# Biases of the second expert layer: an addition on VectorE in place of a bf16 table on TensorE

## The edit

The bias table, its preparation and the two bias matmuls of a step are gone. Rows b1 and b2 are copied to all 128 partitions by DMA (b2b, b1b) ahead of the second expert loop. VectorE adds b1's row while it takes the first product out of PSUM, ScalarE's Gelu reads the sum from SBUF, and VectorE, no longer ScalarE, takes the second product out, adding b2's row. VectorE therefore reads each tile's expert index into registers, as TensorE did. The padding rows move to another place in SBUF.

```diff
-        bz = at("bz", total - 2 * BZ, [BZ], BF16)
-        bias_c = at("bias_c", S0, [NB1])
...
+        b1b = at("b1b", Z + 93184 + 49152, [EXPERTS * FF])
+        b2b = at("b2b", total - 8192, [EXPERTS * D])
...
         # SyncE, after the padding rows
-            sp.wait_ge(sem("bias_split"), 5)
-            sp.wait_ge(sem("bz_zeroed"), 1)
-            for first, width in ((0, FF), (FF, D)):
-                sp.dma_start(bias_rows[...], bias_p[...]).then_inc(sem("bias_rows_out"), 16)
-            sp.wait_ge(sem("bias_rows_out"), 32)
-            sp.dma_start(bz[0:3, :], bias_rows).then_inc(sem("bz_in"), 16)
...
         # SyncE, ahead of the second layer's tile loads
+            sp.dma_start(b2b[:], b2.rearrange("e d -> (e d)").partition_broadcast(P)).then_inc(sem("bias_in"), 16)
+            sp.wait_ge(sem("v_split"), 1)
+            sp.dma_start(b1b[:], b1.rearrange("e f -> (e f)").partition_broadcast(P)).then_inc(sem("bias_in"), 16)
...
         # VectorE's step, between the gl subtraction and destf
+                if l == 1 and 1 <= s <= SLOT_TILES:
+                    t = (c - 1) % 2
+                    w("h_ready1", s)
+                    if s >= 3:
+                        w("act_ready1", s - 2)
+                    nc.vector.tensor_tensor(b.s1[:, t, :], psum[:, 1 + t, :], b1b[:, bass.ds(expert(s - 1, dyn) * FF, FF)],
+                                            ALU.add).then_inc(sem("biased1"), 1)
+                if l == 1 and s >= 3:
+                    w("y_ready1", s - 2)
+                    o = (c - 3) % OUTS
+                    if s - 3 >= OUTS:
+                        count = 16 * ((s - 3) // OUTS) + slot_uses(l, o)
+                        v.wait_ge(sem(f"row_out_{o}"), count if dyn is None else dyn * 2 + count)
+                    nc.vector.tensor_tensor(b.yo[:, o, :], psum[:, 7, 0:D], b2b[:, bass.ds(expert(s - 3, dyn) * D, D)],
+                                            ALU.add).then_inc(sem("yo_ready1"), 1)
...
         # ScalarE's step
-                        w("h_ready1", s)
+                        w("biased1", s)
...
-                        nc.scalar.activation(b.act[:, t, :], psum[:, 1 + t, :], ACT.Gelu).then_inc(sem("act_ready1"), 1)
+                        nc.scalar.activation(b.act[:, t, :], b.s1[:, t, :], ACT.Gelu).then_inc(sem("act_ready1"), 1)
...
-                if s >= 3:
+                if l == 0 and s >= 3:
                     w(f"y_ready{l}", s - 2)
...
         # ScalarE, ahead of its first stack_unit
-            a.wait_ge(sem("bz_in"), 16)
...
         # TensorE's step
-                        w("silu_ready0" if l == 0 else "act_ready1", s - 2)
+                        w("silu_ready0" if l == 0 else "biased1", s - 2)
...
-                        if l == 1:
-                            nc.tensor.matmul(psum[:, bank + t, :], ones_b[:], bz[:, cols], start=True, stop=False)
...
-                    if l == 1:
-                        nc.tensor.matmul(psum[:, 7, 0:D], ones_b[:], bz[:, bass.ds(e * D + EXPERTS * FF, D)],
-                                         start=True, stop=False)
...
         # GpSimd, at the start
-            nc.gpsimd.memset(bz[:], 0.0).then_inc(sem("bz_zeroed"), 1)
-            g_.wait_ge(sem("bias_in"), 32)
-            e8 = slice(0, EXPERTS)
-            steps = [ ... ]      # five copies and subtractions that split the biases in three bf16 parts
```

More of the change, by code:

```diff
@@ L86, in program @@
     xs = [nc.dram_tensor(f"sorted_rows_{l}", (SLOT_TILES * P, ROW), F32).ap() for l in range(2)]
-    bias_rows = nc.dram_tensor("bias_rows", (3, EXPERTS * (FF + D)), BF16).ap()
     yc = [nc.dram_tensor(f"expert_rows_{l}", (TOPK * TOKENS, D), F32).ap() for l in range(2)]
@@ L115, in program @@
         mask_b = keep("mask_b", [P], BF16)
-        ones_b = keep("ones_b", [P], BF16)
         gate_wt = keep("gate_wt", [TOPK, TT])
@@ L166, in program @@
         lb = at("lb", Z + 81920 + 10240, [4 * D])
-        pad_rows = at("pad_rows", Z + 81920 + 12288, [ROW])
+        pad_rows = at("pad_rows", total - 1024, [ROW])
         class Routing:
@@ L223, in program @@
         vraw = at("vraw", Z + 93184 + 49152, [EXPERTS * FF])
-        BZ = EXPERTS * (FF + D)
-        bz = at("bz", total - 2 * BZ, [BZ], BF16)
-        NB1 = FF + D
-        S0 = Z + 122880
-        bias_c = at("bias_c", S0, [NB1])
-        bias_r = at("bias_r", S0 + 4 * NB1, [2, NB1])
-        bias_p = at("bias_p", S0 + 12 * NB1, [3, NB1], BF16)
+        b1b = at("b1b", Z + 93184 + 49152, [EXPERTS * FF])
+        b2b = at("b2b", total - 8192, [EXPERTS * D])
         psum = ctx.enter_context(nc.psum_tensor("psum", [P, 8, 512], F32))
@@ L429, in _ @@
                                  sem("pads_in"), 16)
-            sp.wait_ge(sem("bias_split"), 5)
-            sp.wait_ge(sem("bz_zeroed"), 1)
-            for first, width in ((0, FF), (FF, D)):
-                sp.dma_start(bias_rows[:, EXPERTS * first:EXPERTS * (first + width)].rearrange(
-                    "k (e f) -> e k f", e=EXPERTS), bias_p[0:EXPERTS, :, first:first + width]).then_inc(
-                        sem("bias_rows_out"), 16)
-            sp.wait_ge(sem("bias_rows_out"), 32)
-            sp.dma_start(bz[0:3, :], bias_rows).then_inc(sem("bz_in"), 16)
             sp.wait_ge(sem("ring_full"), all_upto(NIT - 2, ("m", 1)))
@@ L622, in mixture_steps, with expert_registers, expert @@
                 step(s, None, s % 8)
+        def expert_registers(engine):
+            held = {}
+            def expert(t, dyn):
+                if dyn is None:
+                    first, end = t // 8 * 8, min(t // 8 * 8 + 8, SLOT_TILES)
+                    if held.get("rows") != "static":
+                        held.clear()
+                    held["rows"] = "static"
+                    where = tile_expert[0:1, first:end]
+                else:
+                    first, end = LOOP_FROM - 4, LOOP_FROM + 7
+                    if held.get("rows") != "loop":
+                        held.clear()
+                    held["rows"] = "loop"
+                    where = tile_expert[0:1, bass.ds(dyn + first, end - first)]
+                if t not in held:
+                    _, values = nc.values_load_multi_w_load_instructions(
+                        where, engines=[engine], min_val=0, max_val=EXPERTS - 1,
+                        skip_runtime_bounds_check_because="tile_expert is clamped to the experts on the chip")
+                    held.update({first + k: x for k, x in enumerate(values)})
+                return held[t]
+            return expert
         def mixture_vector(v, l):
             b = tb[l]
+            expert = expert_registers(mybir.EngineType.DVE)
             def step(s, dyn, c):
@@ L708, in _ @@
             nc.vector.tensor_copy(ident_b[:], ident)
-            nc.vector.tensor_copy(ones_b[:], cst[:, C_ONES:C_ONES + P])
             nc.vector.tensor_copy(mask_b[:], cst[:, C_MASK:C_MASK + P]).then_inc(sem("bf_consts"), 1)
@@ L873, in _ @@
                                         ALU.add).then_inc(sem("rnn_added"), 1)
+            v.wait_ge(sem("bias_in"), 32)
             mixture_vector(v, 1)
@@ L949, in _ @@
             a.dma_start(gbias[:], gate_b.partition_broadcast(P)).then_inc(sem("gw_in"), 16)
-            a.dma_start(bias_c[0:EXPERTS, 0:FF], b1).then_inc(sem("bias_in"), 16)
-            a.dma_start(bias_c[0:EXPERTS, FF:NB1], b2).then_inc(sem("bias_in"), 16)
             def leave(first, end):
@@ L1128, in _, with split_product @@
                 weigh_scalar(a, 1, c)
-        def split_product(dst, lh, ll, rh, rl, first=True):
-            nc.tensor.matmul(dst, lh, rh, start=first, stop=False)
+        def split_product(dst, lh, ll, rh, rl):
+            nc.tensor.matmul(dst, lh, rh, start=True, stop=False)
             nc.tensor.matmul(dst, ll, rh, start=False, stop=False)
@@ L1154, in mixture_tensor @@
             W2x = W2s if l == 0 else V2s
[L1156 to L1177, removed]
+            expert = expert_registers(mybir.EngineType.PE)
             def step(s, dyn, c):
@@ L1199, in step @@
                             w("act_ready0", s - 2)
-                        if l == 1:
-                            nc.tensor.matmul(psum[:, bank + t, :], ones_b[:], bz[:, cols], start=True, stop=False)
                         split_product(psum[:, bank + t, :], b.gh[:, t, :], b.gl[:, t, :], h[:, cols],
-                                      lo[:, cols], first=(l == 0)).then_inc(sem(f"h_ready{l}"), 1)
+                                      lo[:, cols]).then_inc(sem(f"h_ready{l}"), 1)
                 if 2 <= s < SLOT_TILES + 2:
@@ L1226, in step @@
                                                 W2x[:, bass.ds(e * (FC * D) + k * D, D)],
-                                                start=(k == 0 and l == 0), stop=(k == FC - 1))
+                                                start=(k == 0), stop=(k == FC - 1))
                     last.then_inc(sem(f"y_ready{l}"), 1)
@@ L1451, in _ @@
             pe.wait_ge(sem("v2_in"), 16)
```

(1 more changed line is left out.)

## What the kernel has to compute

```python
for e in range(E):                                   # E = 8, D = 128, F = 512
    h = gelu(flat @ w1[e] + b1[e])
    y = h @ w2[e] + b2[e]
    out = out + comb[:, e:e + 1] * y
```

## Baseline

| what | value |
|---|---|
| time, median of 3 runs | 1279.92 us (1279.38 to 1280.95) |
| the profiled execution's span | 1276.9 us |
| TensorE matmul busy | 1078.3 us, 84% |
| ScalarE busy | 786.4 us, 62% |
| VectorE busy | 706.6 us, 55% |
| GpSimd busy | 493.4 us, 39% |
| gh cast on ScalarE (L914), mean | 271 ns, 71 in the second layer |
| gl subtraction on VectorE (L634), mean | 292 ns |
| 128x512 product of an SBUF and a PSUM tile on VectorE, first layer (L642), mean | 688 ns |
| first gl of the second layer on VectorE starts | 1061.24 us |
| last V2s matmul starts | 1245.9 us |

### One profiled run, no edit

The page is one execution under the profiler, slowest core; times in us unless marked ns, Lnnn a source line. Parts: engine busy times, 40 slices in busy tenths (PEclk is TensorE's granted clock), DMA queues, the critical chain, the costliest instruction groups (busy, mean ns, idle before and its releaser), DMA issues.

```text
span 1276.9 us, 26197 instructions
## 1 busy us (share of the span) xinstructions
PE 1078.3 (84%) x6722; PEld 757.6 (59%) x6748; DVE 706.6 (55%) x1607; ACT 786.4 (62%) x1838; POOL 493.4 (39%) x915
## 2 busy tenths in 40 slices
PE   3658799999999999999988999999356737999990
PEld 3524455555555555555535888888334536888880
DVE  7766566776666676677644444434488911111114
ACT  3426677877888787787764555555465504656553
POOL 4048773333333323333241333333314772333333
PEclk9879999999999999999989999999767977999995
DMA  9921100000000000000033111111530112211116
GB/s 201 171 47 43 34 32 1 2 0 0 0 0 0 0 0 0 0 0 0 2 132 86 46 45 43 45 44 36 171 115 27 49 51 60 54 49 45 52 33 197
DMA packets 70862, 61.04 MB, mean 48 GB/s; under 512 B 7980, under 2 KB 61264, under 8 KB 70803
## 3 DMA queue, kind: packets, MB, share of 16 engines
q1 hardware_dynamic: 61494, 43.06, 14.6%
q0 software_dynamic: 8640, 16.93, 4.1%
q10 hardware_dynamic: 672, 0.36, 0.1%
HBM read 31.83 MB, written 29.41 MB: 48 GB/s over the span
## 4 chain that ended last, share of the span: by engine, by line
PE 67%; POOL 10%; issue 6%; ACT 5%; SPq 4%; DVE 4%; DMA 3%; ACTq 0%; POOLq 0%
PE psum L1341 11%; PE psum L1225 10%; PE psum L1322 10%; PE psum L1282 10%; POOL sorted_rows L1464 8%; PE psum L1211 5%; PE psum L1133 5%; PE psum L1135 4%; PE psum L1134 4%; PE psum L1305 3%; ACT pT L1040 2%; ACT kz L1008 2%; SPq L434 2%; PE psum L1285 2%; SPq L427 2%
## 5 line engine op out<-in xcount | busy, mean ns | idle before, releaser
L729 DVE TENSOR_REDUCE mpart<-psum 128x4 f32<-128x512 f32 x576 | 364.1, 686 | 176.4 <-PE psum L1285 98.3
L1040 ACT ACTIVATE pT<-psum 128x512 f32<-128x512 f32 (+3 forms) x768 | 338.6, 499 | 130.0 <-PE psum L1341 123.0
L1341 PE MATMUL psum<-qm,kz 128*128 128x512 f32 (+2 forms) x768 | 289.4, 406 | 9.7 <-ACT pT L1040 8.6
L1541 POOL TENSOR_SCALAR_AFFINE_SELECT pT<-pT 128x128 f32<-128x128 f32 x512 | 150.3, 304 | 336.3 <-ACT pT L1040 330.8
L1282 PE MATMUL psum<-kz,qs 128*128 128x512 f32 x576 | 236.2, 426 | 15.0 <-ACT qs L1011 11.8
L1488 POOL DMA_INDIRECT expert_rows<-yo,destf x142 | 137.8, 970 | 281.8 <-ACT yo L939 171.3
L1341 PEld LDWEIGHTS psum<-qm,kz 128*128 128x128 f32 x768 | 140.4, 191 | 75.9 <-ACT pT L1040 58.1
L1322 PE MATMUL psum<-pT,Vs 128*32 128x512 f32 (+3 forms) x1536 | 164.4, 500 | 14.6 <-POOL pT L1541 14.5
L1282 PEld LDWEIGHTS psum<-kz,qs 128*128 128x128 f32 x576 | 107.9, 190 | 111.2 <-DVE mpart L729 79.6
L634 DVE TENSOR_TENSOR gl<-psum,gh 128x128 fp32r<-128x128 f32 x142 | 41.4, 292 | 229.0 <-ACT gh L914 229.0
L1464 POOL DMA_INDIRECT sorted_rows<-rows,slot_i x128 | 129.6, 1012 | 74.9 <-issue 36.2
(11 more groups left out here) (213 smaller groups left out, 1653.6 us busy)
## 6 DMA issues: line engine op xcount, KB each, us to landing
sorted_rows<-pad_rows SPq DMA_DIRECT2D x2, 4615.0 KB, 42.2
xg<-sorted_rows SPq DMA_DIRECT2D x142, 65.0 KB, 1.8
yback<-expert_rows SPq DMA_DIRECT2D x16, 512.0 KB, 7.4
wst<-in_W SPq DMA_DIRECT2D x4, 1024.0 KB, 6.3
expert_rows<-yo,destf POOLq DMA_INDIRECT x142, 2.2
xres<-in_x SPq DMA_DIRECT2D x4, 512.0 KB, 8.7
sorted_rows<-rows,slot_i POOLq DMA_INDIRECT x128, 2.3
vraw<-in_w SPq DMA_DIRECT2D x1, 2048.0 KB, 11.7
```

The lines of the kernel that those rows point to most:

```text
L729: nc.vector.reduce_max(mpart[:, :, i, jt], psum[:, bank, :].rearrange("p (j k) -> p j k", j=HPG), AX).then_inc(sem("ring_vec"), 1)
L1040: nc.scalar.activation(pT[:, (g % 4) * HPG + j, 0:width], psum[:, bank, skip:skip + width], ACT.Exp, scale=HD ** -0.5).then_inc(sem("exp_d ...
L1341: nc.tensor.matmul(psum[:, 4 + (NB * n + u) % SCORES, 0:width + skip], kz[n % 2][:, j, jt * P:(jt + 1) * P], qm[n % 2][:, q0 - skip:q0 + w ...
L1541: nc.gpsimd.affine_select(out=blk, in_=blk, compare_op=ALU.is_ge, fill=0.0, base=0, pattern=[[1, P]], channel_multiplier=-1).then_inc(sem( ...
```

## A guess before measuring

The prediction took GpSimd's chain of waits to bound the start and TensorE the second expert loop, with VectorE's ring setting the pace after the change. 1280 less 6 less 12 gave about 1262 us, range 1252 to 1273.

## Timing with the edit

About level: a run takes 0.29% less time than it did.

The changed kernel takes 1277.53 us (median of 20 runs, 1274.09 to 1281.38) where the kernel before takes 1280.63 us (median of 20 runs on the same chips). The ratio is 0.9971, 95% interval 0.996 to 0.9982: faster by 2.3 to 5.1 us. 1262 us was forecast.

What follows compares the result with a forecast made beforehand.

Steps and rivals of the forecast that it cites:

- two terms: Start of the kernel, 6 us less, and second expert loop, 12 us less, both on the path to the end.
- The start: At the start, ScalarE's bias-table wait goes and GpSimd's 6.5 us wait for tk should vanish; counted as 6 us.
- The step's pace: Second expert loop: without bias products, 0.25 us a step, TensorE's own pace falls from 2.45 to 2.2 us.
- The ring: Second expert loop: addition, Gelu, aT copy, gh, gl, then the next addition; about 2.25 us, more if register work shows.
- The failed step: Second expert loop: pace taken as 2.28 us a step, saving 0.17 over 71 tiles, 12 us.
- The way to slower: Second expert loop: VectorE's index work adds 0.35 us a step, loop loses 11 us, kernel 1285 us; slower given 0.04.
- The prediction's rival: Index loads and offsets on VectorE between gl and addition bring the ring to 2.6 us, kernel 1285 us; slower 0.04.
- What was to cost nothing: The yo addition, off ScalarE, and the 2 MB bias load, with over 30 us before the loop, cost nothing.

## Afterwards

### Why the prediction was wrong in size

The kernel gained 3 us and not 18. The direction was right, and of its two terms the first held nearly whole; the second, 12 us from the expert loop, came to nothing. The main cause is the read of the tiles' expert indices on VectorE: once in eight steps it stands, 1.3 us long, between TensorE's product and the addition, behind TensorE's own read, and it gives back what the shorter steps save. With that read moved ahead of the wait for the product, and nothing else changed, the kernel took 1266.0 us against 1277.5.

**The start: 6 us forecast, 5 measured.** The prediction said that ScalarE's first kz would come 10 us earlier without the wait for the bias table, and that GpSimd's 6.5 us wait for tk would vanish. The kz came 12.6 us earlier (71.63 to 58.99 us), the wait vanished, and GpSimd's first mask came 6.6 us earlier (106.00 to 99.37). 1.5 us of it went again between the second and the third iteration's maxima, with TensorE's clock. TensorE was now ahead of GpSimd, whose scatter could start no earlier, and waited 5.2 us for its first masks. Two stretches of the changed kernel (stretch, length, PE busy, PEld, DVE, ACT, POOL, PEclk, DMA share, GB/s):

```profile
95.00:100.00 5.00, 0.21 (x2) 0.00 (x0) 0.85 (x2) 2.80 (x5) 4.07 (x7) 0.83 0.16 50
100.00:105.00 5.00, 4.57 (x16) 2.15 (x16) 1.39 (x2) 1.04 (x3) 4.46 (x12) 0.50 0.10 32
```

The granted clock fell to 0.50 of full, the lower of its two levels, 1.2 GHz, after a stretch in which TensorE was busy 0.21 us of 5. This fall cost nothing: the chain of waits stands on GpSimd there until 111.15 us, and the lead was still 6.6 us at the second iteration's maximum (134.55 to 127.93) and at a product of TensorE behind it (145.53 to 138.90). Behind that product the chain stands on TensorE. These are the stretches around it, in the kernel before and then in the changed one:

```profile
140.00:145.00 5.00, 2.40 (x18) 1.07 (x16) 0.69 (x1) 2.44 (x7) 4.21 (x8) 1.00 0.12 40
145.00:150.00 5.00, 4.47 (x33) 2.98 (x34) 3.58 (x6) 3.26 (x7) 2.56 (x10) 1.00 0.06 18
```

```profile
135.00:140.00 5.00, 2.87 (x22) 1.46 (x23) 0.69 (x1) 1.19 (x2) 3.82 (x10) 0.93 0.12 40
140.00:145.00 5.00, 5.00 (x26) 3.25 (x24) 4.00 (x6) 3.52 (x7) 1.97 (x7) 0.73 0.02 5
```

With the clock down the steps of TensorE in the chain took 0.43 us each where they took 0.23 before, and the lead was 5.2 us at a later product that waits for GpSimd (159.80 to 154.64). TensorE had waited the same three times for GpSimd ahead of the fall, 1.4 to 1.7 us each, in both kernels; why the clock fell in one of them only stays open. From the third iteration on the lead is 5.2 us and stays so to the last: 176.57 to 171.42 us, 641.43 to 636.19. With the wait moved and all else as before, the kernel ran 4.2 to 9.1 us faster, 5.05 by the medians, so the start is enough for the whole measured gain.

The two profiled executions differ by 2.4 us only, not 5.2. About 2.0 of the 2.8 us come from one place that has nothing to do with the change, where the one of before was quicker; the rest has no cause shown here, though the granted clock from 680 to 685 us was 0.80 where it was 1.00 before. At that place, near 650 us, VectorE splits expert weights in SBUF while GpSimd masks pT, and the chain of waits stands on GpSimd, in the kernel before and after for

```profile
652.53 5.08 POOL pT L1541 x4
```

```profile
647.29 7.12 POOL pT L1540 x4
```

With the old start and the new loop it was 7.12 us too, with the new start and the old loop 7.20, and in the four other variants 7.12 or 7.13; only the profile of before shows 5.08. This goes with neither half of the change. The order of the starts does not decide it either, as the masks began 0.07 us after VectorE's first cast in both (652.53 after 652.46, 647.29 after 647.22 us); what does stays open. The Trainium skill, page "SBUF — State Buffer", section "Who interferes with whom", has a VectorE instruction with two SBUF inputs contend with a GpSimd instruction that reads SBUF, and the later one wait. The trace agrees in kind: four masks that take 0.29 us each alone ended 7.12 us after the first began, 0.15 us after VectorE's last subtraction of two SBUF tiles.

**The step's pace: right.** TensorE's bias products were put at 0.25 us a step and its own pace without them at 2.2; with one fixed row added to every tile and no index read on VectorE (1263.45 us), TensorE is the limit in a part of each turn, and there its steps stand 2.15 us apart (1118.53, 1120.68, 1122.83 in the chain of waits), so the products cost 0.30. The ring through VectorE's addition, Gelu, aT copy, gh and gl was put at 2.25 us; measured 2.23 (1113.10 to 1115.33). That this ring and not TensorE would set the pace was right as well.

**The failed step: "I take 2.28 as pace: 0.17 by 71 is 12 us".** The prediction took 2.25 us for the ring, 0.03 us a step for register work on VectorE, and set the sum against 2.45 us a step before. The term that failed is the 0.03: VectorE's index read costs 1.61 us a turn of eight steps (20.81 us with it, 19.20 without it and with a fixed row), 0.20 us a step. So an average step of the changed loop takes 20.80 / 8 = 2.60 us, eight steps of 2.23 and 3.0 us at the loop's edge. An average step before takes 20.69 / 8 = 2.59 us as well, not 2.45, as TensorE's own index read adds 1.1 to 1.2 us to each turn. That second error would have done little harm, since TensorE's read stays in both loops: with VectorE's read moved out of the way a step takes 19.41 / 8 = 2.43 us, 0.16 less than before, and the loop from its first gl to its last V2s matmul took 174.6 us, 10.0 less than the 184.7 before, of the 12 forecast. The rows of the kernel before gave the price of such a read, the 0.96 us "issue" gap of TensorE once a turn, and it was not carried over to the engine that was to do the same read. The changed loop alone, with the old start, took 1281.47 us, ratio 1.0007.

**Why 3.0 us for a read of 1.3.** Without a read on VectorE the loop's edge costs 19.20 - 8 x 2.23 = 1.4 us already, by TensorE's read. The two reads do not overlap. TensorE reads its indices, then multiplies; VectorE has passed gl but its read comes in program order behind its wait for the product, so it starts when the product is done. Without any read on VectorE a turn took 19.20 us, with the read ahead of the wait 19.41, behind it 20.81, and with two reads behind it 22.13, or 23.2 to 23.4 where the granted clock fell behind TensorE's gap. So 1.4 of the 1.6 us that the read costs are its place. The Trainium skill, page "Runtime: NRT & Kernel Launch", section "The ~15µs preamble/postamble breakdown", gives about 1.3 us for a `TENSOR_LOAD` of a few registers from HBM in the launch sequence. The kernel's own loads on VectorE, from a tile in SBUF, agree in size: 0.61 to 1.44 us, the median 1.29.

**The way to slower.** The prediction's rival named the right mechanism, index work on VectorE between gl and the addition, with 0.35 us a step and a ring of 2.6 us, and so 1285 us. The average step did take 2.60 us, but in part by luck: of the 0.37 us above the ring's 2.23, VectorE's read gave 0.20 and TensorE's own 0.17. It forecast a loss of 11 us in the loop only because the 2.6 was set against 2.45 and not the 2.59 that a step before really took.

**What was to cost nothing did.** The yo addition delays nobody by much (TensorE waits 0.7 us for it in all, GpSimd 4.2), and the 2 MB of bias rows arrive ahead of the loop: the lead at its first gl is 2.45 us, as 2.6 at the first expert loop.

### What to carry to other kernels

Take a loop's pace from one whole turn, not from its steady steps: what happens once in a turn (here 1.1 to 1.2 us of register reads) belongs to both sides of the comparison. When work moves to an engine that then needs run-time indices, the index read moves too, with its 1.3 us; look whether it is put behind a semaphore wait, and read ahead of the wait, where one moved line brought about 10 us here. And look in such a diff for the wait at the far end of the program that goes with the removed data: it was the only part that paid.

### What the runs showed of the hardware

A register load on VectorE blocks the engine's program in order: two of them cost 1.29 + 0.03 + 1.29 us, none of it beside the wait that stood before them.

A gap can cost more than its length, and its length alone does not tell. With two loads in a row TensorE idled 2.31 us and its granted clock then fell to 0.53 over the next 3 us; that turn grew by 2.4 us for 1.3 us of added load. In two other turns of the same run it idled 2.40 and 2.45 us, the clock stayed at 1.00, and the turns grew by 1.3 us, the load alone. With gaps of 1.0 to 1.5 us (one load) the clock stayed at 1.00 over the whole stretch from 1100 to 1200 us.

A fallen clock costs nothing where another engine carries the chain of waits: at 100 to 105 us the changed kernel's TensorE ran at 0.50 and the lead stayed at 6.6 us, as GpSimd was the limit; at 139 to 143 us, where TensorE was the limit, a like fall took 1.5 us.
